# Projection weights loaded in attention, norms moved between region steps, and a new order of attention's products

### What does this kernel compute?

```python
h = _layernorm(x) * (1 + ca) + sa                       # 4 batches x 512 rows x 512
# attention: 16 heads of 32; softmax(q k^T / sqrt(32)) v, then the projection
out = softmax(q @ k.T * norm) @ v                       # per batch and head, 512 x 512 scores
x = x + ga * (out @ Wproj.T + bproj)
h = _layernorm(x) * (1 + cb) + sb
logits = h @ gate_w                                     # router, 8 experts, top 2
sh = gelu(h @ sw1 + sb1) @ sw2 + sb2 + gelu(h @ swd) @ swu    # shared expert, 4 x 512 rows
# routed experts: the same form on gathered rows, capacity 320 for each of the two choices
x = x + gb * (routed + 0.2 * sh)
```

### What was edited?

It does three things. In attention, the order in which TensorE issues a group's products is another: four scores ahead first, then pairs of scores ahead, with weighings and counts later; ScalarE copies the denominators and negates the maxima at other places. The projection's weights get a buffer of their own that holds the values of one batch first, and are loaded inside attention, behind the last weighing that reads that batch. In the projection block, TensorE no longer waits for the bias; region 0's transposes stand between the last projections; the norm and the routing of batches 2 and 3 lie between the steps of region 0 (batch 3 from its add on), and other small pieces are placed at other steps. Signatures and names of arguments are left out of the diff.

```diff
--- before.py
+++ after.py
@@ -501,7 +501,9 @@
...
         stacks = k.sb("a0_stacks", [P, RING, 2, 4, S], F32R, stack=st)
-        v = k.sb("a0_v", [P, B, TB, D], stack=st)
+        v_rest = k.sb("a0_v", [P, B - 1, TB, D], stack=st)
+        v = [wproj] + [v_rest[:, b, :, :] for b in range(B - 1)]
         ones, zeros = k.sb("a0_ones", [P, HN], stack=st), k.sb("zero_rows", [P, 1, D], stack=st)
...
@@ -557,7 +559,10 @@
...
                         load_stacks(g + RING)
+                sp.wait_ge(weighed, TB * ((QUADS - 1) * B + 1))
+                sp.dma_start(wproj[:, :, :], ins["wproj"]).then_inc(w_loaded, 16)
                 sp.wait_ge(x_loaded, 16 * B)
+                sp.wait_ge(w_loaded, 16)
...
@@ -640,39 +645,41 @@
...
-                    for s in range(5):
+                    for s in range(4):
                         ahead(s)
+                    for s in range(4):
                         score_t(g, s)
+                    ahead(4)
                     ahead(5)
-                    weigh(g, 0)
-                    ahead(6)
-                    score_t(g, 5)
-                    ahead(7)
-                    score_t(g, 6)
-                    ahead(8)
-                    score_t(g, 7)
+                    score_t(g, 4)
                     if g > 0:
                         count(g - 1, 1)
+                    ahead(6)
+                    ahead(7)
+                    score_t(g, 5)
+                    weigh(g, 0)
+                    ahead(8)
                     ahead(9)
-                    score_t(g, 8)
+                    for s in (6, 7, 8):
+                        score_t(g, s)
                     ahead(10)
-                    weigh(g, 1)
                     ahead(11)
                     score_t(g, 9)
+                    weigh(g, 1)
                     ahead(12)
-                    score_t(g, 10)
                     ahead(13)
-                    score_t(g, 11)
+                    for s in (10, 11):
+                        score_t(g, s)
                     ahead(14)
+                    ahead(15)
+                    for s in (12, 13):
+                        score_t(g, s)
                     weigh(g, 2)
-                    ahead(15)
-                    score_t(g, 12)
+                    score_t(g, 14)
                     if g + 1 < GROUPS:
                         turn_max(g + 1)
-                    score_t(g, 13)
+                    score_t(g, 15)
                     count(g, 0)
-                    score_t(g, 14)
-                    score_t(g, 15)
                     weigh(g, 3)
...
@@ -707,16 +714,15 @@
...
                         take_ctx(g - 1)
-                    for s in range(9):
+                    for s in range(7):
                         weights(g, s)
...
                         take_den(g - 1)
-                    for s in range(9, 13):
+                    for s in range(7, 15):
                         weights(g, s)
...
                         negate(g + 1)
-                    for s in range(13, 16):
-                        weights(g, s)
+                    weights(g, 15)
                 take_ctx(GROUPS - 1)
...
@@ -1159,7 +1165,7 @@
...
         assert NT == FC
-        wproj, bias = sb("wproj", [P, KC, D]), sb("bproj", [P, D])
+        bias = sb("bproj", [P, D])
         x_raw, y_sb = late[:, 0:5, :], late[:, 5:10, :]
...
@@ -1289,7 +1295,6 @@
...
-                sp.dma_start(wproj[:, :, :], ins["wproj"]).then_inc(proj_loaded, 16)
                 sp.dma_start(bias[:, :], ins["bproj"].broadcast_to([P, D])).then_inc(proj_loaded, 16)
...
@@ -1322,7 +1327,7 @@
...
                     for c in range(FC):
-                        if isinstance(v, int) and v == 0 and c == 1:
+                        if isinstance(v, int) and v == 0 and c == 4:
                             norm.scale(pool, B - 1)
...
@@ -1357,7 +1362,7 @@
...
                         if first:
-                            pe.wait_ge(router.t_taken, 2 * TB)
+                            pe.wait_ge(router.t_taken, TB)
                     elif c in (None, 1):
...
@@ -1430,13 +1435,13 @@
...
-                            router.tensor(pe, 2)
                             for a in range(2, STEPS - 1):
...
                                 output(a - 1, (a - 1) % 2, used)
-                                if a == 5:
+                                if a == 2:
+                                    router.tensor(pe, 2)
+                                if a == 7:
                                     router.tensor(pe, 3)
-                            count()
                             return last_steps(used)
...
@@ -1450,6 +1455,8 @@
...
                         hidden(STEPS - 1, 0, used)
+                        if isinstance(v, int) and v == 0:
+                            count()
                         if not after:
...
@@ -1479,17 +1486,20 @@
...
-                pe.wait_ge(proj_loaded, 32)
                 for n in range(10):
...
                 router.tensor(pe, 0)
-                for n in range(10, 14):
+                for n in (10, 11):
                     project(n // TB, n % TB)
+                for c in (0, 1):
+                    turn(0, 4, c, first=True)
+                for n in range(12, NT):
+                    project(n // TB, n % TB)
+                for c in (2, 3):
+                    turn(0, 4, c, first=True)
+                pe.wait_ge(xt_split, KC)
                 router.tensor(pe, 1)
-                for n in range(14, NT):
-                    project(n // TB, n % TB)
-                for c in range(KC):
-                    turn(0, 4, c, first=True)
                 loops(pe, body)
...
@@ -1533,12 +1543,14 @@
...
                                 step(c // 8, c % 8, used)
-                                if c == 0:
+                                if c == 1:
                                     router.scalar(act, 2)
-                                    center(B - 1)
-                                if c == 4:
+                                    norm.root(act, 3)
+                                if c == 2:
+                                    center(3)
+                                if c == 6:
                                     router.scalar(act, 3)
-                                if c == 7:
+                                if c == 8:
                                     act.wait_ge(exp_in, 1)
...
@@ -1562,14 +1574,15 @@
...
-                for b in range(2):
-                    norm.root(act, b)
-                    center(b)
-                    router.scalar(act, b)
+                norm.root(act, 0)
+                center(0)
+                router.scalar(act, 0)
+                norm.root(act, 1)
+                center(1)
+                take_x(0, 4)
+                router.scalar(act, 1)
                 norm.root(act, 2)
                 center(2)
-                take_x(0, 4)
-                norm.root(act, 3)
                 loops(act, body)
...
@@ -1609,7 +1622,7 @@
...
                     for a in range(STEPS):
-                        if a == 4 and after:
+                        if a == (12 if isinstance(v, int) and v == 0 else 4) and after:
                             dve.wait_ge(y_done, STEPS * v + 1)
...
@@ -1740,27 +1753,33 @@
...
-                    if v == 0 and a == 3:
-                        norm.shift(dve, B - 1)
-                    if v == 0 and a == 7:
+                    if v == 0 and a == 0:
+                        norm.shift(dve, 2)
+                    if v == 0 and a == 1:
+                        norm.add(dve, 3)
+                        norm.statistics(dve, 3)
+                    if v == 0 and a == 2:
+                        norm.columns(dve, 3)
+                    if v == 0 and a == 5:
+                        norm.shift(dve, 3)
+                    if v == 0 and a == 8:
                         chances()
-                    if v == 0 and 9 <= a <= 14:
+                    if v == 0 and 10 <= a <= 15:
                         next(chosen, None)
...
-                dve.wait_ge(proj_loaded, 32)
+                dve.wait_ge(proj_loaded, 16)
                 project(0, range(TB))
-                for b in range(B):
+                for b in range(3):
                     norm.add(dve, b)
                     norm.statistics(dve, b)
-                    if b + 1 < B:
-                        project(b + 1, range(0, 2))
+                    project(b + 1, range(0, 2))
                     norm.columns(dve, b)
-                    if b + 1 < B:
-                        project(b + 1, range(2, TB))
+                    project(b + 1, range(2, TB))
+                    if b < 2:
                         norm.shift(dve, b)
-                    if b == 2:
+                    if b == 1:
                         split_branch(0, 0)
...
@@ -2367,9 +2386,10 @@
...
             ctx_t = k.sb("ctx_t", [P, QUADS, B, S], stack=ctx_stack)
-            attention0(k, ctx_t)
+            wproj = k.sb("wproj_sb", [P, KC, D], stack=ctx_stack)
```

(13 more changed lines are left out.)

### Where does the old version spend its time?

The page is one execution under the profiler, slowest core; times in us unless marked ns, Lnnn a source line. Parts: engine busy times, 40 slices in busy tenths (PEclk is TensorE's granted clock), DMA queues, the critical chain, the costliest instruction groups (busy, mean ns, idle before and its releaser), DMA issues. The chain is left out here.

```text
span 2690.9 us, 30802 instructions
## 1 busy us (share of the span) xinstructions
PE 2273.4 (84%) x10163; PEld 1633.3 (61%) x10164; DVE 1174.8 (44%) x1882; ACT 746.6 (28%) x1282; POOL 738.9 (27%) x616
## 2 busy tenths in 40 slices
PE   6995888877899999999999999999656770999980
PEld 4672333335777878989878888887524440566640
DVE  3333777645464444343444434444257752111114
ACT  4222555512222223222232322222212220212211
POOL 0002666534122622111222112122244414000016
PEclk8996999987999999999999999999877775999995
DMA  6538476241233643131331322213242217411215
GB/s 250 204 142 234 134 213 183 63 153 52 97 128 117 245 166 114 63 118 49 135 135 62 135 94 104 104 62 145 78 156 86 88 41 252 172 65 62 67 63 186
DMA packets 105384, 337.72 MB, mean 126 GB/s; under 512 B 10176, under 2 KB 10560, under 8 KB 89088
## 3 DMA queue, kind: packets, MB, share of 16 engines
q1 hardware_dynamic: 79072, 253.31, 28.0%
q0 software_dynamic: 18736, 64.50, 6.5%
q10 hardware_dynamic: 7504, 19.01, 1.8%
HBM read 240.62 MB, written 96.03 MB: 125 GB/s over the span
## 5 line engine op out<-in xcount | busy, mean ns | idle before, releaser
L1332 POOL TENSOR_TENSOR e_w_lo<-e_w_raw,e_w_hi 128x512 fp32r<-128x512 f32 x192 | 261.0, 1359 | 955.8 <-ACT e_w_hi L1525 955.8
L1381 PE MATMUL e_h<-e_x_hi,e_w_hi 128*128 128x512 f32 (+1 forms) x1024 | 362.8, 354 | 22.4 <-ACT e_branch_g_raw L1517 13.9
L1382 PE MATMUL e_h<-e_x_lo,e_w_hi 128*128 128x512 f32 (+1 forms) x1024 | 360.1, 352 | 0.0
L1383 PE MATMUL e_h<-e_x_hi,e_w_lo 128*128 128x512 f32 (+1 forms) x1024 | 360.0, 352 | 0.0
L1634 DVE CAST e_g_hi<-e_g_raw 128x640 fp32r<-128x640 f32 (+1 forms) x192 | 90.6, 472 | 603.4 <-ACT e_g_raw L1517 602.8
L1420 PE MATMUL e_y<-e_w_hi,e_g_hi 128*128 128x512 f32 x832 | 329.4, 396 | 0.0
L1421 PE MATMUL e_y<-e_w_lo,e_g_hi 128*128 128x512 f32 x832 | 325.0, 391 | 0.0
L1422 PE MATMUL e_y<-e_w_hi,e_g_lo 128*128 128x512 f32 x832 | 324.7, 390 | 0.0
L1517 ACT ACTIVATE e_g_raw<-e_h,e_b_sb 128x512 f32<-128x512 f32 (+1 forms) x256 | 155.8, 609 | 449.2 <-PE e_h L1383 441.4
L1525 ACT ACTIVATE e_w_hi<-e_w_raw 128x512 fp32r<-128x512 f32 x192 | 121.3, 632 | 377.4 <-PE e_y L1422 372.5
L1381 PEld LDWEIGHTS e_h<-e_x_hi,e_w_hi 128*128 128x128 f32 x1024 | 193.8, 189 | 52.1 <-DVE e_w_lo L1624 12.6
(11 more groups left out here) (273 smaller groups left out, 3187.6 us busy)
## 6 DMA issues: line engine op xcount, KB each, us to landing
e_w_raw<-in_w SPq DMA_DIRECT2D x96, 1024.0 KB, 6.8
dispatch<-zero_rows POOLq DMA_DIRECT2D x19, 1024.0 KB, 9.8
qk_parts<-a_parts SPq DMA_DIRECT2D x16, 1024.0 KB, 4.3
a_stacks<-qk_parts SPq DMA_DIRECT2D x32, 512.0 KB, 8.0
wmod_sb<-in_wmod SPq DMA_DIRECT2D x12, 1024.0 KB, 8.2
ctx_t<-dispatch SPq DMA_DIRECT2D x8, 1280.0 KB, 7.9
expert_out<-ctx_t ACTq DMA_DIRECT2D x8, 1280.0 KB, 8.4
e_x<-dispatch SPq DMA_DIRECT2D x39, 256.0 KB, 2.6
```

The source lines that it names most:

```text
L1332: pool.tensor_tensor(w2l[:, c % 2, :], w2_raw[:, c // GROUP % 2, c % GROUP, :], w2h[:, c % 2, :].bitcast(F32), ALU.subtract).then_inc(w2_s ...
L1381: pe.matmul(out, wh[:, c, :], xh[:, c, rows], start=(c == 0), stop=False)
L1382: pe.matmul(out, wh[:, c, :], xl[:, c, rows], start=False, stop=False)
L1383: mm = pe.matmul(out, wl[:, c, :], xh[:, c, rows], start=False, stop=(c == KC - 1))
```

### How long did it take before?

| | us |
|---|---|
| median of 3 runs | 2695.81 (2684.65 to 2701.72) |
| profiled execution, its own time | 2692.72 |
| its span in the trace | 2690.9 |
| TensorE busy, weight load busy | 2273.4 (84%), 1633.3 (61%) |
| VectorE, ScalarE, GpSimd busy | 1174.8 (44%), 746.6 (28%), 738.9 (27%) |
| mean granted TensorE clock | 0.919 |

### What did the forecast say?

No engine was taken as full in attention; handshakes filled the rest of each group. From 2696 us, 38 for attention and 20 behind it gave 2638; predicted 2640 us, 2610 to 2676.

### Did it help?

Change in run time: -1.7%.

The changed kernel takes 2649.53 us (median of 4 runs, 2647.42 to 2652.85) against 2691.14 us for the kernel before: a ratio of 0.9833, 95% interval 0.9808 to 0.9857, or 42 us less. The profiled execution has a span of 2646.7 us, 44.2 us shorter.

The account below looks back on a forecast made before the run.

Parts of the forecast that it names:

- attention's term: Attention, new product order: 2.5 us less a group over 15 groups, 38 us.
- The wait on VectorE: Attention: the transpose of the maxima waits on VectorE, 18.2 us in 12 groups; more work is put before it.
- 15.2 us a group: Attention: stepping both orders through with mean durations gives 18.5 us a group before and 15.2 after.
- 14 us as TensorE's own pace: Attention: by mean durations TensorE needs about 14 us of an 18.7 us group; no engine is full.
- The rival that would have made it slower: Attention: stack loads and negated-max row set the pace, 2 us more a group; 2725 us; slower by over 1% 0.02.
- The 5 to 6 us forecast for the idle time in front of the projection: Behind attention TensorE stands 11.6 us for bias and weights; 5 to 6 us of it go.
- The 20 us net behind attention: From attention's end until region 0 runs at pace: gaps shrink, new waits subtracted, clock kept warmer; 20 us net.
- 5 to 8 us of waits in front of weight splits: Region 0: norm pieces of batches 2 and 3 stand before weight splits, where TensorE will wait 5 to 8 us.
- a warmer clock: Behind attention: the clock is kept warmer, counted within the 20 us net without its own size.
- the old 8.5: Behind attention: 8.5 us wait on VectorE's weight split behind the last shift, forecast to be spread.

Follow-up runs that it names:

- 16.95 us a group: Kernel before, last score ahead in front of the third weighing and first count of denominators behind the last transposed score: 2671.75 us against 2697.93, ratio 0.9906.

### Why was the prediction right, and where its sizes were off?

- **The main cause** of the 42 us (2691.1 to 2649.5) is the order of the products in attention: put into the kernel before alone it took the time from 2695.5 to 2671.4 us. The moved norms and transposes come next (2695.5 to 2676.4 us alone), the early load of the projection's weights last (2691.2 us alone). And within the order it is mostly one move. With the last score ahead issued in front of the third weighing instead of behind it, and nothing else changed, the kernel took 2672.5 us against 2697.9, and a group of attention 17.20 us instead of 18.54. The transpose of the maxima needs VectorE's last reduction (1.22 us) behind the last score; before, only one 0.4 us product stood between them, and TensorE stood 1.08 us a group. With a weighing between them too (1.0 us) it does not wait.
- **The direction and the range** (2640 forecast, 2610 to 2676, 2650 measured) were right. Of the 58 us forecast, attention was to give 38 and gave 24.5; what lies behind it was to give 20 and gave 24.2 up to the end of region 0, of which the rest of the program lost 4.4 in the profiled execution. The saving was thus forecast 14 us too large. The time itself is only 10 us off by luck: the kernel before, forecast from at 2696 us, has a median of 2691 with its fourth run. And 3.6 of attention's 24.5 us are a lift of the clock that the change is not shown to cause (below).
- **The step that missed** is the size of attention's term: 2.5 us less in each of 15 groups, 38 us. A group fell by 1.47 us (18.54 to 17.07), and only the 13 groups behind the loading of the stacks run at that pace, 19.1 us; the second group takes 29 us in both kernels. The last group, which has no scores ahead, took 20.1 us from its transpose of the maxima to the end instead of 26.3. Some 2.7 us of that are the order's: a kernel with the old order and only the early weight load took 23.6 us there, and of these 0.9 are its last count at the lower clock (1.93 us instead of 1.06). The other 3.6 us or so are the clock, which in the kernel before was 0.76 of full speed from 528 to 538 us. They are not shown to come from the change: the old order with the early load was granted 1.00 in the same part of its last group. Less 0.9 us by which the first groups ended later, attention gave 24.5 us, not 38.
- **The wait on VectorE** was named rightly, but its 18.2 us in 12 groups are the idle time of the weight load in front of the transpose. The transpose itself stood 13.0 us in these 12 groups, 1.08 us each, and that is what could be won.
- **Why 15.2 us a group was too short.** The forecast stepped the new order through with mean durations, with 14 us as TensorE's own pace, and came to 15.2 us a group, of which it gave 0.8 us back. The starts in the changed kernel's timeline give two scores each 0.47 us, eight small products 1.0 us, and about 0.1 us more at each change from one kind of product to another: in the rows below, one score takes from 404.06 to 404.39 and two from 405.38 to 405.95, where one score within a kind takes 0.235. These are TensorE's rows of one group of the changed kernel (start, us, work, idle before):

```profile
400.65 1.20 PE L600 MATMUL a_scores<-a_stacks 96*128 96x512 f32 x4
...
401.68 0.63 PE L615 MATMUL a_scores_t<-a_stacks 97*128 97x512 f32 x2
...
402.76 0.99 PE L615 MATMUL a_scores_t<-a_stacks 97*128 97x512 f32 x2 [0.45 <-ACT a_prob L711]
...
404.06 0.39 PE L615 MATMUL a_scores_t<-a_stacks 97*128 97x512 f32 x1
...
404.39 1.06 PE L635 MATMUL a_den<-a_prob_sums,a_ones 128*32 128x512 f32 x8
...
405.38 0.72 PE L600 MATMUL a_scores<-a_stacks 96*128 96x512 f32 x2
...
405.95 0.39 PE L615 MATMUL a_scores_t<-a_stacks 97*128 97x512 f32 x1
```

  Summed over the group, the starts leave about 14.7 us of issue and 2.4 us of waits, most of them for exponentials (an estimate from these starts): nine small ones such as the 0.6 us between 401.68 + 0.47 and 402.76. The idle times in the records show only 0.9 us of them, as a record is 0.39 us long where the next product can start after 0.235. The Trainium skill, "TensorE: Matmul & The Clock Gate", section "Single matmul latency", gives (398 + N)/2.4 ns for one 16-bit product at the full clock, 379 ns for 512 columns, and under "Back-to-back issue gap" about 216 ns for the isolated gap from one to the next; the trace has 0.39 us and 0.235 us for these float32r products, close to both. The same section gives about 131 ns for a sustained stream in which each product has its own weight load. These scores have one each and start every 235 ns, so that figure was not met by these float32r products.
- **Exponentials were not the whole rest.** In the changed kernel with exponentials of half the columns (0.38 us instead of 0.60), which changes the softmax's numbers, the group was still 16.59 us: a wait of 0.74 us on VectorE's maxima appeared. So relieving ScalarE alone does not bring the group to 15.2 us.
- **The rival that would have made it slower**, the loads of the stacks and of the row of negated maxima becoming the pace of each group, did not come. DMA went from 0.65 to 0.75 busy in the stretch from 400 to 450 us, and between 300 and 500 us no wait of TensorE ends in a transfer. One such wait stands in both kernels, in the second group, for the row of negated maxima: 8.5 us before, 9.4 us after.
- **The 5 to 6 us forecast for the idle time in front of the projection** were right: it fell from 11.64 to 5.84 us. By itself the early load was worth 4.3 us of the whole time (2695.5 to 2691.2, interval 1.3 to 7.0). In its profiled execution the clock ran lower for part of the projection.
- **The 20 us net behind attention** were two terms: 5 to 6 for the load and so 14 to 15 for the moved norms and transposes. The norms gave more: alone they took the kernel from 2695.5 to 2676.4 us, and the stretch from the first projection product to the end of region 0's sums from 214.3 to 196.6 us. TensorE's large idle times behind that first product, 10.4, 1.4, 3.2 and 8.5 us, became 1.6, 2.2 and 4.4 us in the changed kernel, 15.3 us less. The forecast had 5 to 8 us of waits in front of weight splits: these are 5.0 us (4.4 and 0.6), and the other 3.8 us are what is left of older waits. In the same stretch TensorE was busy 3.8 us less, at a clock of 0.93 of full speed instead of 0.89; the forecast named a warmer clock and gave it no size of its own.

### What carries over to other kernels?

Where a product needs another engine's result on the product just issued, look at how much work of TensorE stands between them, and put work there that is ready; one such line was worth 25 us by itself here (interval 17 to 28), 17 of them in the 13 groups at full pace. Sum the waits from starts, not from the idle times of the records, and add the cost of changes between kinds of product, before a floor is named. And expect the next chain (here VectorE's, 0.5 us behind ScalarE's) to take over as soon as one is relieved.

### What did the runs show of the hardware?

- **A TensorE that hardly stood was not always granted the full clock.** In the changed kernel with half the exponentials, three groups had a stretch at 0.50 to 0.67 of full speed and took 18.13 us instead of 16.59. Right in front of one of them lies a group in which TensorE had been busy 15.38 of 16.59 us and had idled 0.74 us at most in one place. At 18.5, 17.1 and 16.95 us a group the windows of the middle of attention show 1.00, though at 16.95 TensorE was busier (16.36 us). What set the fall off is open.
- **VectorE's small splits slow down beside GpSimd.** In the changed kernel, from 606 us on, while GpSimd gated and scaled, VectorE's cast and subtraction of the weights took 1.13 and 1.67 us; with GpSimd at rest the same two took 0.41 and 0.69 us:

```profile
606.67 1.13 DVE L1635 CAST e_w_hi<-e_w_raw 128x512 fp32r<-128x512 f32 x1
607.83 1.67 DVE L1637 TENSOR_TENSOR e_w_lo<-e_w_raw,e_w_hi 128x512 fp32r<-128x512 f32 x1
...
619.74 0.41 DVE L1635 CAST e_w_hi<-e_w_raw 128x512 fp32r<-128x512 f32 x1
620.18 0.69 DVE L1637 TENSOR_TENSOR e_w_lo<-e_w_raw,e_w_hi 128x512 fp32r<-128x512 f32 x1
```

  The Trainium skill, "GPSIMD Engine Reference", section "Specifications", says that GpSimd shares its SBUF interfaces with VectorE, with contention for VectorE instructions of two SBUF inputs or in a 2-port mode; these rows agree for the subtraction, which has two inputs. The cast has one, and no row shows in which mode it ran, nor has a run taken GpSimd's work away. So the splits between region steps are longer where GpSimd works on a norm beside them. That this is part of why 4.4 us of the old 8.5 are left is a reading of these rows, and no run tried it.
